# First attention of a fused kernel: output projection spread over later cycles, score matmuls and row maxima at later ticks, the first marks of each group on VectorE

### Which function is being tuned?

```python
draft = einsum('bhqd,bhkd->bhqk', qr, kr) + causal            # qr, kr: rotated q and k
_, draft_indices = jax.lax.top_k(draft, 128)                  # every row keeps its 128 largest
mask = full(neg).at[..., draft_indices].set(0.0); mask = where(causal_future, neg, mask)
scores = einsum('bhqd,bhkd->bhqk', qr, kr) / sqrt(16) + mask
out = einsum('bhqk,bhkd->bhqd', softmax(scores), v)
x = x + out.transpose(0, 2, 1, 3).reshape(B, Sq, Dm) @ Wo.T
```

### Which lines change?

Four things change in the first attention's loop:

- The output projection of a finished batch (except the last) is issued one block per 54 ticks, where the four came 5 ticks apart; the four transposes come first, 8 ticks apart, into a buffer of four blocks (it was two).
- Score matmuls begin at tick -25 (was -27), row maxima at -22 (was -26), both 2.1 ticks apart (was 2.25); the small steps around them move along.
- The first 6 of a group's 24 marks (the first pair of heads) run on VectorE, in ticks 111 to 113; GpSimd does the other 18. The waits count 18 marks a group.
- In `close_group`, the wait for the group's marks moves from ahead of the second count to behind it, and the second count takes three tiles between drains in place of one.

```diff
@@ -1630,4 +1630,6 @@
 STEPS = (6, 8, 8)
+SPREAD = 54
 DAMPED = 0.9
-BEGIN, END = -27, CYCLE * (GROUPS - 1) + 224
+MARKS = TILES - 2 * NQ
+BEGIN, END = -27, CYCLE * (GROUPS - 1) + 240
 
@@ -1650,2 +1652,9 @@
 
+def batch_done(now, begin, apart, last_apart, count):
+
+
+    return [TB * b + n for b in range(B) for n in range(count)
+            if CYCLE * (4 * b + 3) + begin + n * (apart if b < B - 1 else last_apart) == now]
+
+
 def select_attention_loop(nc, name, x, ident, a, v_ones, wo, qk_far, guess_far, x_far):
@@ -1676,3 +1685,3 @@
         heads = st.sb("heads", [P, TB, D])
-        oT = st.sb("oT", [P, 2, KT, P])
+        oT = st.sb("oT", [P, TB, KT, P])
         osb = st.sb("osb", [P, S])
@@ -1807,5 +1816,5 @@
                     load_state(g)
-                for g, _ in due(now, -3):
+                for g, _ in due(now, 1):
                     write_rows(2 * g)
-                for g, _ in due(now, 23):
+                for g, _ in due(now, 24):
                     write_rows(2 * g + 1)
@@ -1813,3 +1822,3 @@
                     load_unit(2 * g + n)
-                for g, i in due(now, 120, 1, B - 1):
+                for g, i in due(now, 200, 1, B - 1):
                     if g == GROUPS - 2:
@@ -1817,12 +1826,11 @@
                             sp.wait_ge(closed, GROUPS - 1)
-                            sp.wait_ge(marked, TILES * (GROUPS - 1))
+                            sp.wait_ge(marked, MARKS * (GROUPS - 1))
                         load_x(i)
-                for g, n in due(now, 196, 1, 2):
-                    if g % 4 == 3:
-                        load_old(TB * (g // 4) + n)
-                for g, n in due(now, 208, 5, TB):
-                    if g % 4 == 3 and g < GROUPS - 1:
-                        write_new(TB * (g // 4) + n)
-                    if g % 4 == 3 and n < 2:
-                        load_old(TB * (g // 4) + n + 2)
+                for n in batch_done(now, 196, 1, 1, 2):
+                    load_old(n)
+                for n in batch_done(now, 216, SPREAD, 5, TB):
+                    if n < NT - TB:
+                        write_new(n)
+                    if n % TB < 2:
+                        load_old(n + 2)
             sp.wait_ge(x_loaded, 16 * (B - 1))
@@ -1859,3 +1867,4 @@
                         pe.wait_ge(closed, g + 1)
-                    pe.wait_ge(marked, TILES * g + 2 * NQ * (pair + 1))
+                    if pair:
+                        pe.wait_ge(marked, MARKS * g + 2 * NQ * pair)
                 for side in range(2):
@@ -1914,3 +1923,3 @@
                 for k in range(KT):
-                    last = pe.matmul(wide[:, :], oT[:, n % 2, k, :], wo[:, k, :], start=k == 0, stop=k == KT - 1)
+                    last = pe.matmul(wide[:, :], oT[:, n % TB, k, :], wo[:, k, :], start=k == 0, stop=k == KT - 1)
                 last.then_inc(wo_ready, 1)
@@ -1919,8 +1928,6 @@
             for now in range(BEGIN, END):
-                for g, n in due(now, 198, 5, TB):
-                    if g % 4 == 3:
-                        turn_heads(TB * (g // 4) + n)
-                for g, n in due(now, 203, 5, TB):
-                    if g % 4 == 3:
-                        project_out(TB * (g // 4) + n)
+                for n in batch_done(now, 198, 8, 5, TB):
+                    turn_heads(n)
+                for n in batch_done(now, 206, SPREAD, 5, TB):
+                    project_out(n)
                 for g, n in due(now, 152, 34, 2):
@@ -1931,5 +1938,5 @@
                     turned_scores(g, i)
-                for g, tile in due(now, -27, 2.25, 4 * TB):
+                for g, tile in due(now, -25, 2.1, 4 * TB):
                     scores(g, tile)
-                for g, n in due(now, -7, 26, 2):
+                for g, n in due(now, -3, 23, 2):
                     turn_tops(2 * g + n)
@@ -1989,5 +1996,5 @@
                 act.wait_ge(heads_ready, n + 1)
-                if n >= 2:
-                    act.wait_ge(wo_ready, n - 1)
-                copy(oT[:, n % 2, :, :], wide[:, :].rearrange("p (k c) -> p k c", k=KT))
+                if n >= TB:
+                    act.wait_ge(wo_ready, n - TB + 1)
+                copy(oT[:, n % TB, :, :], wide[:, :].rearrange("p (k c) -> p k c", k=KT))
                 act.drain().then_inc(heads_moved, 1)
@@ -2002,7 +2009,6 @@
                     move_out(2 * g + n)
-                for g, n in due(now, -4, 26, 2):
+                for g, n in due(now, 0, 23, 2):
                     move_tops(2 * g + n)
-                for g, n in due(now, 200, 5, TB):
-                    if g % 4 == 3:
-                        move_heads(TB * (g // 4) + n)
+                for n in batch_done(now, 200, 8, 5, TB):
+                    move_heads(n)
 
@@ -2024,3 +2030,3 @@
                 col, w = column(h, t), (t + 1) * P
-                if tile == 0:
+                if tile == 2 * NQ:
                     pool.wait_ge(settled, 11 * g + 5)
@@ -2035,3 +2041,3 @@
                     lower(g, tile)
-                for tile in range(TILES):
+                for tile in range(2 * NQ, TILES):
                     mark(g, tile)
@@ -2062,4 +2068,4 @@
                     b, h = (2 * k + side) % 3, 2 * pair + side
-                    if t and g >= 2:
-                        dve.wait_ge(marked, TILES * (g - 2) + 2 * (NQ * pair + t - 1) + side + 1)
+                    if t and g >= 2 and pair:
+                        dve.wait_ge(marked, MARKS * (g - 2) + 2 * (NQ * (pair - 1) + t - 1) + side + 1)
                     dve.tensor_tensor_reduce(kept_scores(g, h, t) if t else s[b][:, 0:w], s[b][:, 0:w], causal[:, S - w:S],
@@ -2190,3 +2196,3 @@
 
-            def mark_again(g, tile):
+            def mark(g, tile):
                 h, t = tile_of(tile)
@@ -2254,12 +2260,17 @@
                     dve.drain()
-                for tile in range(TILES):
-                    h, t = tile_of(tile)
-                    col, w = column(h, t), (t + 1) * P
-                    dve.tensor_scalar(above[:, 0, 0:w], kept_scores(g, h, t), state[g % 2][:, MID, col:col + 1], 0.0,
-                                      ALU.is_ge, ALU.add, accum_out=kept[:, col:col + 1])
+                for first in range(0, TILES, 3):
+                    three = [(n, *tile_of(first + n)) for n in range(3)]
+                    for n, h, t in three:
+                        dve.tensor_scalar(above[:, n, 0:(t + 1) * P], kept_scores(g, h, t),
+                                          state[g % 2][:, MID, column(h, t):column(h, t) + 1], 0.0,
+                                          ALU.is_ge, ALU.add, accum_out=kept[:, column(h, t):column(h, t) + 1])
+                    dve.drain()
+                    for n, h, t in three:
+                        dve.tensor_tensor(below[:, n, 0:(t + 1) * P], kept_scores(g, h, t), above[:, n, 0:(t + 1) * P],
+                                          ALU.subtract)
                     dve.drain()
-                    dve.tensor_tensor(below[:, 0, 0:w], kept_scores(g, h, t), above[:, 0, 0:w], ALU.subtract)
-                    dve.drain()
-                    dve.max(next8[:, col, :], below[:, 0, 0:w])
+                    for n, h, t in three:
+                        dve.max(next8[:, column(h, t), :], below[:, n, 0:(t + 1) * P])
                     dve.drain()
+                dve.wait_ge(marked, MARKS * (g + 1))
                 for n in range(11):
@@ -2268,3 +2279,3 @@
                 for tile in range(TILES):
-                    mark_again(g, tile)
+                    mark(g, tile)
                 dve.drain()
@@ -2275,3 +2286,2 @@
                 with dve.If(still_open):
-                    dve.wait_ge(marked, TILES * (g + 1))
                     count_again(g)
@@ -2312,2 +2322,10 @@
                     threshold(g, n)
+                for g, n in due(now, 111, 1, 3):
+                    if n == 0:
+                        dve.wait_ge(settled, 11 * g + 5)
+                        if g >= 1:
+                            for side in range(2):
+                                dve.wait_ge(turned_ready[side], 12 * (g - 1) + 3)
+                    mark(g, 2 * n)
+                    mark(g, 2 * n + 1)
                 for g, _ in due(now, 118):
@@ -2318,7 +2336,7 @@
                     next_eight(g, tile)
-                for g, tile in due(now, -26, 2.25, 4 * TB):
+                for g, tile in due(now, -22, 2.1, 4 * TB):
                     row_max(g, tile)
-                for g, _ in due(now, -9):
+                for g, _ in due(now, -5):
                     split_tops(2 * g)
-                for g, _ in due(now, 9):
+                for g, _ in due(now, 11):
                     split_tops(2 * g + 1)
@@ -2326,5 +2344,4 @@
                     out_rows(2 * g + n)
-                for g, n in due(now, 206, 5, TB):
-                    if g % 4 == 3:
-                        add_out(TB * (g // 4) + n)
+                for n in batch_done(now, 211, SPREAD, 5, TB):
+                    add_out(n)
 
```

### What did one profiled run look like?

How to read it: one execution, slowest core, us unless ns; L and a number is a source line. 1 busy time by engine, 2 the same in 40 slices (tenths; PEclk the granted TensorE clock), 3 DMA queues, 4 the chain that set the end, 5 groups by cost and what they waited for, 6 DMA issues and landing times. The chain is left out here.

```text
span 3109.9 us, 35952 instructions
## 1 busy us (share of the span) xinstructions
PE 2053.6 (66%) x9194; PEld 1198.8 (39%) x9194; DVE 1776.4 (57%) x6288; ACT 1322.6 (43%) x3567; POOL 1103.2 (35%) x1198
## 2 busy tenths in 40 slices
PE   3757742666667776606676566557487988888847
PEld 2536631333323332303333235345354545445335
DVE  4354447888768876767758623444355455554243
ACT  1121127777767875706847421111133333333311
POOL 0002204777647773723746820000133333233100
PEclk9857755555665556555565578668677878778768
DMA  2021121111111111101110200000222212121011
GB/s 73 0 95 56 62 59 32 33 33 41 38 47 33 37 36 52 32 0 33 40 44 18 71 21 4 14 8 34 71 70 63 69 57 72 47 70 59 12 21 54
DMA packets 106095, 132.98 MB, mean 43 GB/s; under 512 B 45480, under 2 KB 45608, under 8 KB 104976
## 3 DMA queue, kind: packets, MB, share of 16 engines
q1 hardware_dynamic: 105872, 130.61, 14.3%
HBM read 90.28 MB, written 40.24 MB: 42 GB/s over the span
## 5 line engine op out<-in xcount | busy, mean ns | idle before, releaser
L1955 ACT ACTIVATE at0l_sgn<-at0l_rest,at0l_state 128x256 bf16<-128x256 f32 (+2 forms) x648 | 390.3, 607 | 64.4 <-DVE at0l_state L2110 45.5
L1867 PE MATMUL at0l_turned<-at0l_q_stack,at0l_k_stack 50*128 50x512 f32 (+3 forms) x512 | 282.8, 552 | 178.7 <-DVEq L2283 108.2
L1219 DVE CUSTOM_DVE_ANT_0 at1l_s<-at1l_s,at1l_causal 128x128 f32<-128x128 f32 (+3 forms) x512 | 241.1, 516 | 164.0 <-PE at1l_s L981 158.8
L1955 ACT ACTIVATE at0l_sgn<-x,at0l_state 128x256 bf16<-128x256 f32 (+2 forms) x504 | 303.2, 606 | 37.1 <-DVE at0l_state L2110 28.2
L2018 POOL TENSOR_TENSOR at0l_below<-at0l_rest,at0l_above 128x256 f32<-128x256 f32 (+2 forms) x216 | 195.2, 912 | 311.3 <-DVE at0l_above L2142 311.0
L1848 PE MATMUL at0l_s<-at0l_k_new,at0l_q_new 48*128 48x128 f32 (+3 forms) x512 | 202.4, 586 | 148.8 <-DVE at0l_top L2065 132.0
L1113 ACT ACTIVATE at1l_prob<-at1l_turned 128x512 f32<-128x512 f32 (+1 forms) x384 | 180.9, 523 | 261.8 <-PE at1l_turned L995 259.8
L1969 ACT ACTIVATE at0l_prob<-at0l_turned 128x512 f32<-128x512 f32 (+1 forms) x384 | 183.6, 514 | 246.8 <-PE at0l_turned L1874 243.6
L2030 POOL TENSOR_SCALAR at0l_drop<-at0l_rest,at0l_thr 128x256 bf16<-128x256 f32 (+2 forms) x216 | 263.9, 1238 | 29.7 <-DVE at0l_thr L2169 29.7
L1867 PEld LDWEIGHTS at0l_turned<-at0l_q_stack,at0l_k_stack 50*128 50x128 f32 x512 | 129.3, 252 | 259.5 <-issue 220.6
L2018 POOL TENSOR_TENSOR at0l_below<-x,at0l_above 128x256 f32<-128x256 f32 (+1 forms) x168 | 151.6, 912 | 206.1 <-DVE at0l_above L2142 206.0
(11 more groups left out here) (596 smaller groups left out, 4624.9 us busy)
## 6 DMA issues: line engine op xcount, KB each, us to landing
at1l_qk_far<-at1l_roped SPq DMA_DIRECT2D x32, 512.0 KB, 2.9
at0l_q_new<-at_qk_far SPq DMA_DIRECT2D x192, 64.0 KB, 2.2
at0l_q_stack<-at_qk_far SPq DMA_DIRECT2D x192, 64.0 KB
at1l_q_stack<-at1l_qk_far SPq DMA_DIRECT2D x192, 64.0 KB, 2.2
at1l_k_stack<-at1l_qk_far SPq DMA_DIRECT2D x192, 64.0 KB, 2.2
at_qk_far<-at0p_roped SPq DMA_DIRECT2D x20, 512.0 KB, 2.8
at0l_k_new<-at_qk_far SPq DMA_DIRECT2D x192, 32.0 KB, 1.8
at0l_k_stack<-at_qk_far SPq DMA_DIRECT2D x192, 32.0 KB
```

What stands on the lines that cost most here:

```text
L1219: dve.tensor_tensor_reduce(s[k % 3][:, 0:w], s[k % 3][:, 0:w], causal[:, S - w:S], 1.0, 3 * NEG, ALU.add, ALU.max, top[:, p // 2 % 2, j, q ...
L1867: pe.matmul(bank[:, at:at + (TB - key) * P], k_st[row:row + ROWS, u % 2, key * P:(key + 1) * P], q_st[row:row + ROWS, 2 * (u % 2) + pair % ...
L1955: act.activation(sgn[:, n % 3, 0:w], kept_scores(g, h, t), ACT.Sign, scale=-1.0, bias=state[g % 2][:, MID, col:col + 1], accum_out=signs[: ...
```

### How fast was the old version?

| what | value |
|---|---|
| median time | 3113.23 us |
| the profiled execution's own time | 3111.62 us |
| its span | 3109.9 us |
| PE busy over the span | 2053.6 us (66%) |
| DVE busy over the span | 1776.4 us (57%) |
| ACT busy over the span | 1322.6 us (43%) |
| POOL busy over the span | 1103.2 us (35%) |
| marks on POOL, two groups of rows | 263.9 us + 205.4 us, 384 marks |
| first to last start of the first attention's marks | 532.8 us to 1804.2 us |

### Faster or slower?

Change in run time: -2.3%.

| kernel | median | range | runs |
|---|---|---|---|
| before | 3114.45 us | 3111.66 to 3120.14 | 6 |
| changed | 3043.75 us | 3035.3 to 3050.37 | 6 |

The ratio is 0.9769 with a 95% interval of 0.9752 to 0.9787: the changed kernel is 2.3% faster, by about 71 us. Its profiled execution took 3045.7 us.

What follows compares the result with a forecast made beforehand. No engine is full: issue order and waits between engines set the pace, VectorE nearest its limit. Gains of 31 + 15 + 42 = 88 us gave 3025 us, 8 times in 10 between 2985 and 3078 us.

Steps and rivals of the forecast that it cites:

- The group counted again: In the group whose thresholds are counted twice: VectorE's whole 26.95 us wait goes, fewer drains give perhaps 5 us; together about 31 us.
- The marks on VectorE: First pair's marks: TensorE's 59.8 us of waits set against about 32 us of added VectorE work; net perhaps 15 us gained.
- The spread projection: At three batch ends inside the loop: half of 29 us lost at each is regained, 14 us each, 42 us.
- way to a slower kernel: VectorE's 32 us of marks count fully, earlier scores delay TensorE 48 us, spreading gains nothing: near 3162 us; slower, chance 0.05.

### Why was the prediction right, and where it was wrong?

The forecast was 3025 us, range 2985 to 3078; measured were 3043.75 us. The direction and the range held, but the sum of 88 us was built from three terms, of which one was right, one did not appear at all and one was three times too large; a part as large as any was not in it. That 88 us came near the measured 71 us is luck in good part: the two poor terms together were some 45 us too high, and the part left out brought 32 us.

- **The group counted again (31 us forecast).** One group's thresholds do not settle, and VectorE counts it again while all other engines stand still. Its wait of 26.95 us for GpSimd's marks was to vanish under the count, with 5 us more from fewer drains. With only this part undone the kernel took 3074.43 us, by the ratios 29 us more. The count was on the path of all engines: in the kernel before, TensorE, ScalarE and GpSimd show no work at all from 1341 to 1395 us. The mechanism and the sum are right, the split is not. The drains were worth more than the 5 us said, for which no row stood (48.3 to 39.4 us, 8.9 us). The wait that this put back was 16.3 us and not 26.95, since with six marks on VectorE GpSimd has less to do and VectorE reaches the wait later; an error of 10.6 us one way and one of 3.9 us the other hide behind a sum that fits.
- **The marks on VectorE (15 us gained forecast).** This step failed. It took TensorE's wait of 59.8 us for the marks as time to be won, less 2 us of VectorE's work a group, and cut the remaining 28 us to 15 without saying why. First, 30.3 us of the 59.8 us were a single wait ahead of the very first group, while the loop was filling; in the changed kernel TensorE waits 31.4 us at the same place. Second, in the steady groups the next release was close behind: TensorE also needs the group closed, which takes VectorE about 3.7 us from the complete flag. In the kernel before that is about 6.3 us after the threshold, against 7.9 us for the marks, so no more than 1.6 us a group was to be had, some 20 us in all (an estimate from these times). Third, the marks on VectorE stand ahead of the settling steps that lead to the flag and cost 3.6 us a group there, not 2. The flag came 6.18 us after the threshold instead of 2.64 us, and the transposed scores started 9.9 us after it instead of 7.9 us. With all marks back on GpSimd the kernel took 3038.96 us, not slower than the 3043.75 us.
- **The spread projection (42 us forecast).** The place was right and the size wrong. It took half of the 29 us lost at each batch end as the gain, with no row for the half that is lost again. With the projection bunched again the kernel took 3059.68 us, so the spreading is worth about 14 us in the changed kernel. It takes 32 us off the three batch ends and returns more than half in other cycles and in the tail, in part because a projected block holds the shared PSUM bank while an ordinary group's weighting waits (8.8 us in one place).
- **The later ticks (no term).** The prediction named them only in its way to a slower kernel, as a hindrance to TensorE. With only the old ticks put back the kernel took 3076.83 us, so they are worth about 32 us, as much as the second count. The rows to see it by were there. VectorE waited 236 us for scores in the loop of the kernel before, and the distance from scores to row maxima in the diff went from one tick to three. With the row maxima alone moved ahead by two ticks, so that this distance is one tick again, 23 of the 32 us were lost. The two parts meet in the cycles beside a projection: at the old ticks the spreading made the seven cycles that are neither the first four nor a batch's end 28.3 us longer (523.0 against 494.7 us, with all marks on GpSimd), and at the new ones they are 496.1 us.

The rows of the kernel before for the two waits, the first of TensorE's for marks and then VectorE's for scores (us, times):

```profile
540.33 0.76 PE L1867 MATMUL at0l_turned<-at0l_q_stack,at0l_k_stack 50*128 50x512 f32 x1 [30.32 <-POOL at0l_drop L2030]
```

```profile
  DVE x L2065: 128.2, 54
  DVE at0l_s L2065: 57.7, 20
  DVE at0l_rest L2065: 50.5, 32
```

The main cause of the measured gain is thus two parts of like size, each measured by undoing it alone in the changed kernel: scores and row maxima at later ticks, above all row maxima three ticks behind their scores instead of one (about 32 us), and the second count that no longer waits for GpSimd's marks and drains less often (about 29 us); the spread projection adds about 14 us and the marks on VectorE nothing or a loss. As ratios, 0.0102 + 0.0093 + 0.0046 - 0.0025 = 0.0216, of 0.0231 measured. Each of the four is uncertain by about 0.003.

Two things stay open. The tail after the last threshold (1776.25 us before, 1698.13 us in the changed kernel) grew from 70.6 to 79.6 us. Of that, 3.7 us are the later start of the transposed scores (11.8 us after the threshold instead of 8.2). TensorE's clock differs as well: 32 to 40 us after the last threshold the kernel before shows (columns: stretch, its length, busy us of PE, PEld, DVE, ACT and POOL, granted clock, DMA share, GB/s)

```profile
1808.00:1816.00 8.00, 7.48 (x44) 3.98 (x48) 0.68 (x2) 4.69 (x10) 0.00 (x0) 0.89 0.00 1
```

and the changed kernel, 32 to 40 and 40 to 48 us after its own,

```profile
1730.00:1738.00 8.00, 8.00 (x51) 4.28 (x42) 0.68 (x2) 3.65 (x7) 0.00 (x0) 0.71 0.00 0
1738.00:1746.00 8.00, 7.48 (x31) 3.64 (x33) 0.00 (x0) 3.16 (x6) 0.00 (x0) 0.50 0.00 0
```

that is, first nearly the higher level (2.4 GHz) against a mixture of the two, then the lower one (1.2 GHz), after TensorE had been busy in both. No run here isolates what moved the rise. The second open thing is the sum: four parts that each shift the others in time need not add exactly; 0.0015 of the ratio is left over, within the intervals.

### What carries over to other kernels?

When a static schedule is interleaved by hand, look first at how far apart a producer's issue and its consumer's issue stand in the two engines' orders: a consumer one step behind waits at every hiccup of the producer, and moving it two steps later was worth more here than moving work between engines. Before counting a wait as a gain, split it into its occurrences (one of 30.3 us was the filling of the loop) and ask what the waiter would wait for next. Work moved to another engine goes into that engine's order, and what it pushes back there may be the next release.

### What did the runs show of the hardware?

VectorE's idle time at a branch on a flag depended on the way it went. After the flag of a settled group, whose closing jumps over the code of the second count, VectorE stood idle for 3.8 to 4.1 us (14 of the changed kernel's 16 groups; in the last it waits for TensorE); in the one group that goes into that code it stood idle for 0.83 us. What the time is spent on, no row shows.

The same mark costs VectorE more while GpSimd is marking too. From the view of the lines by shape, the kernel before in the reopened group (1394 to 1403 us), where GpSimd had finished:

```profile
L2194 DVE TENSOR_SCALAR at0l_drop<-x,at0l_thr 128x512 bf16<-128x512 f32 x7 | 3.1, 481 | 0.0
L2194 DVE TENSOR_SCALAR at0l_drop<-x,at0l_thr 128x384 bf16<-128x384 f32 x7 | 2.6, 415 | 0.0
L2194 DVE TENSOR_SCALAR at0l_drop<-x,at0l_thr 128x256 bf16<-128x256 f32 x7 | 2.2, 349 | 0.1
```

and the changed kernel from 600 to 1270 us, where GpSimd's marks run at the same time:

```profile
L2036 POOL TENSOR_SCALAR at0l_drop<-x,at0l_thr 128x512 bf16<-128x512 f32 x20 | 31.1, 1562 | 0.0
...
L2200 DVE TENSOR_SCALAR at0l_drop<-x,at0l_thr 128x512 bf16<-128x512 f32 x8 | 5.4, 718 | 0.0
...
L2200 DVE TENSOR_SCALAR at0l_drop<-x,at0l_thr 128x384 bf16<-128x384 f32 x8 | 5.1, 675 | 0.0
L2200 DVE TENSOR_SCALAR at0l_drop<-x,at0l_thr 128x256 bf16<-128x256 f32 x8 | 4.1, 550 | 0.0
```

VectorE's marks take 200 to 260 ns more each (550, 675 and 718 ns against 349, 415 and 481 ns), and GpSimd's hardly change (1562 ns for 512 elements, where the longest mark of any shape in the kernel before took 1563 ns). The changed kernel has both cases in itself: its 24 marks of the reopened group, with GpSimd idle (1331 to 1342 us), average 344 to 346, 411 and 478 ns, and each of its other 96, with GpSimd at work, took over 520 ns. No run here held GpSimd idle with VectorE's marks in their new place, so that GpSimd is the cause is argued from these rows and not shown by itself.

The Trainium skill, page "SBUF — State Buffer", section "SBUF: two separate sides", says that VectorE and GpSimd share a pair of ports as an exclusive lock held for a whole instruction, so that the one that comes second is fully blocked; for VectorE it says so of instructions in a two-port performance mode or with two inputs in SBUF. No row here names the mode of a mark. That some contention exists fits the rows; a block for a whole GpSimd mark of up to 1.56 us does not, since no VectorE mark took over 0.80 us and VectorE's timeline has no idle time between them.

GpSimd is slowed elsewhere: beside VectorE's second count two of its marks, started at 1289.20 and 1298.93 us, took 1.94 and 2.12 us, the longest of the kernel. Both began while VectorE ran the subtractions of that count.
